# Handing over softmax maxima by groups of four heads in a block-sparse attention kernel

## The diff under test

The maxima are handed over for each group of four heads. All slots form one stream, four in every step: the last 24 slots of a unit's 72 are made in that unit's own steps 0 to 5, and the first 48 in steps 6 to 17 of the unit before. Ahead of the first unit stand 48 slots. Group 0 is handed over at step 15 of the unit before, group 1 at step 6 of the unit itself; in the first stretch the transpose of group 0 stands behind the 40th slot. VectorE forms the negated maxima a step before the transpose. The output of group 0 is turned at steps 11 and 12, where it was 16 and 17. Scores wait at steps 0 and 9, each for its own group.

```diff
-R0_MAX, R1_MAX = MAX_SLOTS // 2, MAX_SLOTS // 2
-R0_FIRST, R0_ROUND = R0_MAX + 1, R0_MAX + 5
+GROUP_SLOTS = MAX_SLOTS // 2
+PER_STEP = MAX_SLOTS // UNIT_STEPS
+FIRST_SLOTS, TURN_FIRST = GROUP_SLOTS + 12, GROUP_SLOTS + 4
+OWN_STEPS = (MAX_SLOTS - FIRST_SLOTS) // PER_STEP
+R0_FIRST, R0_ROUND = FIRST_SLOTS // 2 + 1, MAX_SLOTS // 2 + 6
...
-OUT_AT = UNIT_STEPS - 2
-PRIOR_OUT_AT = 2
-SHIFT_AT = UNIT_STEPS - 3
-
-PER_STEP = [4 if q - PRIOR_OUT_AT in (0, 1) else 5 for q in range(SHIFT_AT)]
...
+PRIOR_OUT_AT, OUT_AT = 2, STEPS + 2
+SHIFT_AT = {0: UNIT_STEPS - 3, 1: OWN_STEPS}
...
+def slots_of(q):
+    return range(FIRST_SLOTS + PER_STEP * q - (MAX_SLOTS if q >= OWN_STEPS else 0), FIRST_SLOTS + PER_STEP * (q + 1) - (MAX_SLOTS if q >= OWN_STEPS else 0))
...
# GpSimd
-            def shift_rows(b, hf, first=None):
+            def shift_rows(b, hf, g, used):
...
+                wait_apart(pool, work_used[0], used)
                 for part in range(2):
                     for e in range(2):
                         row = 64 * e + ROWS + part
-                        pool.dma_start(Qst[hf][row:row + 1, e, :, :].rearrange("o j (s q) -> o (j s) q", q=BLOCK),
-                                       mT[hf][64 * part:64 * part + 64, 64 * e:64 * e + 64]).then_inc(m_in[hf], 16)
+                        pool.dma_start(Qst[hf][row:row + 1, e, 2 * g:2 * g + 2, :].rearrange("o j (s q) -> o (j s) q", q=BLOCK),
+                                       mT[hf][g][32 * part:32 * part + 32, 64 * e:64 * e + 64]).then_inc(m_in[hf][g], 16)
...
# VectorE
-            def shift(uses, b, hf):
-                n = 2 * b + hf
+            def negate(uses, b, hf, g):
+                n = 2 * (2 * b + hf) + g
+                of = mx[:, 2 * g:2 * g + 2, :]
...
+            def keep_shift(uses, b, hf, g):
                 dve.wait_ge(work_full[0], uses.next(0))
-                dve.wait_ge(m_in[hf], 64 * b)
-                nc.vector.tensor_copy(mT[hf][:], WORK[0].bitcast(f16)[:, 0:P]).then_inc(work_used[0], 1)
+                need(dve, m_in[hf][g], 64 * b)
+                nc.vector.tensor_copy(mT[hf][g][:], WORK[0].bitcast(f16)[0:BLOCK, 0:P]).then_inc(work_used[0], 1)
...
-                for q in range(UNIT_STEPS + 1):
-                    if ahead:
-                        for i in range(TAKEN_BY[q], TAKEN_BY[q + 1]):
+                for q in range(UNIT_STEPS):
+                    if ahead or q < OWN_STEPS:
+                        for i in slots_of(q):
                             max_slot(uses, i)
+                    if q == OWN_STEPS - 1:
+                        negate(uses, b, hf, 1)
+                    if ahead and q == SHIFT_AT[0] - 1:
+                        negate(uses, *ahead, 0)
...
# TensorE
             def scores(b, hf, q, p):
                 R = 2 * b + hf
                 g, step = divmod(q, STEPS)
+                if step == 0 and p == 0:
+                    pe.wait_ge(m_in[hf][g], 64 * (b + 1))
...
-                for i in range(MAX_SLOTS):
-                    if i in (0, MAX_SLOTS // 2):
+                for i in range(FIRST_SLOTS):
+                    if i in (0, GROUP_SLOTS):
                         pe.wait_ge(stack_in[0][i > 0], 192)
+                    if i == TURN_FIRST:
+                        shift(uses, 0, 0, 0)
                     max_slot(uses, i, 0)
...
-                pe.wait_ge(m_in[hf], 64 * (b + 1))
                 for q in range(UNIT_STEPS + (0 if ahead else 1)):
-                    slots = iter(range(TAKEN_BY[q], TAKEN_BY[q + 1]) if ahead else ())
+                    mine = q < OWN_STEPS
+                    slots = iter(slots_of(q) if mine or ahead and q < UNIT_STEPS else ())
+                    of = (b, hf) if mine else ahead
...
-                    if q == SHIFT_AT and ahead:
-                        shift(uses, *ahead)
+                    if q == SHIFT_AT[1]:
+                        shift(uses, b, hf, 1)
+                    if q == SHIFT_AT[0] and ahead:
+                        shift(uses, *ahead, 0)
```

More of the change, by code:

```diff
@@ L35 @@
 MAX_SLOTS = HH * STEPS
-R0_MAX, R1_MAX = MAX_SLOTS // 2, MAX_SLOTS // 2
-R0_FIRST, R0_ROUND = R0_MAX + 1, R0_MAX + 5
+GROUP_SLOTS = MAX_SLOTS // 2
[3 more added lines that the diff above has]
+R0_FIRST, R0_ROUND = FIRST_SLOTS // 2 + 1, MAX_SLOTS // 2 + 6
 R0_BEFORE = R0_FIRST - 2
-R1_ROUND = R1_MAX
+R1_FIRST, R1_ROUND = FIRST_SLOTS // 2, MAX_SLOTS // 2
 PAIRS = HH // 2
@@ L43 @@
 BOTH = ROWS + 2
-OUT_AT = UNIT_STEPS - 2
-PRIOR_OUT_AT = 2
-SHIFT_AT = UNIT_STEPS - 3
-PER_STEP = [4 if q - PRIOR_OUT_AT in (0, 1) else 5 for q in range(SHIFT_AT)]
-TAKEN_BY = [min(sum(PER_STEP[:q]), MAX_SLOTS) for q in range(UNIT_STEPS + 2)]
-assert TAKEN_BY[SHIFT_AT] == MAX_SLOTS
+PRIOR_OUT_AT, OUT_AT = 2, STEPS + 2
+SHIFT_AT = {0: UNIT_STEPS - 3, 1: OWN_STEPS}
 ALL_TILES = BATCH * TILES
@@ L69, in max_part @@
     return (pair, j // 2, j % 2, j % 2) if j < 4 else (pair, j - 2, None, j % 2)
+def slots_of(q):
+    return range(FIRST_SLOTS + PER_STEP * q - (MAX_SLOTS if q >= OWN_STEPS else 0), FIRST_SLOTS + PER_STEP * (q + 1) - (MAX_SLOTS if q >= OWN_STEPS else 0))
 def work0_uses(ahead, what, j=0):
     def maxima(step):
-        return -(-TAKEN_BY[step + 1] // 2) if ahead else 0
-    shift = int(bool(ahead))
-    return {"prior_out1": maxima(PRIOR_OUT_AT + j) + j + 1, "shift": R0_MAX + 3, "out0": maxima(OUT_AT + j) + shift + j + 3, "out1": j + 5}[what]
+        return PER_STEP // 2 * (step + 1 if ahead else min(step + 1, OWN_STEPS))
+    if what == "prior_out1":
+        return maxima(PRIOR_OUT_AT + j) + j + 1
+    if what == "shift1":
+        return maxima(SHIFT_AT[1]) + 3
+    if what == "out0":
+        return maxima(OUT_AT + j) + j + 4
+    if what == "shift0":
+        return maxima(SHIFT_AT[0]) + 6
+    return maxima(UNIT_STEPS) + j + 6
 def need(engine, sem, value):
@@ L150, in program @@
             mx = sb("mx", [P, PAIRS, BLOCKS_OF_64 + 2])
-            mm = sb("mm", [P, P], f16)
-            mT = [sb(f"mT{i}", [P, P], f16) for i in range(2)]
+            mm = sb("mm", [P, 2, BLOCK], f16)
+            mT = [[sb(f"mT{i}_{g}", [BLOCK, P], f16) for g in range(2)] for i in range(2)]
             rcp = sb("rcp", [P, HALF, 4])
@@ L223, in program @@
         qk_stored, v_stored = sems("qk_stored", 2), sems("v_stored", 2)
-        stack_in, v_in, m_in = [sems(f"stack_in{i}_", 2) for i in range(2)], sems("v_in", 2), sems("m_in", 2)
+        stack_in, v_in, m_in = [sems(f"stack_in{i}_", 2) for i in range(2)], sems("v_in", 2), [sems(f"m_in{i}_", 2) for i in range(2)]
         st_full, exped, pv_done = sems("st_full", 2), sems("exped", 2), sems("pv_done", 3)
@@ L377, in _ @@
                 rsqrt(b, 1)
-            def shift_rows(b, hf, first=None):
-                R = 2 * b + hf - 1
-                wait_apart(pool, work_used[0], R0_BEFORE + R0_ROUND * R + work0_uses(True, "shift") if first is None else R0_FIRST)
+            def shift_rows(b, hf, g, used):
+                wait_apart(pool, work_used[0], used)
                 for part in range(2):
@@ L398, in unit @@
                     add_group(*prior, 1, [before + work0_uses(ahead, "prior_out1", j) for j in range(2)])
+                shift_rows(b, hf, 1, before + work0_uses(ahead, "shift1"))
+                add_group(b, hf, 0, [before + work0_uses(ahead, "out0", j) for j in range(2)])
                 if ahead:
-                    shift_rows(*ahead)
-                add_group(b, hf, 0, [before + work0_uses(ahead, "out0", j) for j in range(2)])
-                if not ahead:
+                    shift_rows(*ahead, 0, before + work0_uses(ahead, "shift0"))
+                else:
                     add_group(b, hf, 1, [before + work0_uses(ahead, "out1", j) for j in range(2)])
-            rounds(pool, lambda: shift_rows(0, 0, first=True), unit)
+            rounds(pool, lambda: shift_rows(0, 0, 0, TURN_FIRST // 2 + 1), unit)
             def norm_scale(n, turn, var, mv, var_eps, rs, ready):
@@ L726, in max_slot @@
                 nc.vector.tensor_reduce(mx[:, pair, col:col + 1], WORK[r][:, 0:width], AX.X, ALU.max).then_inc(work_used[r], 1)
-            def shift(uses, b, hf):
-                n = 2 * b + hf
-                dve.wait_ge(work_used[0], uses.base[0] + uses.n[0])
-                dve.wait_ge(work_used[1], uses.base[1] + uses.n[1])
-                nc.vector.tensor_tensor(mx[:, :, 0:2], mx[:, :, 0:2], mx[:, :, BLOCKS_OF_64:BLOCKS_OF_64 + 2], ALU.max).then_inc(dve_step, 1)
+            def negate(uses, b, hf, g):
+                n = 2 * (2 * b + hf) + g
+                of = mx[:, 2 * g:2 * g + 2, :]
+                for r in range(2):
+                    dve.wait_ge(work_used[r], uses.base[r] + uses.n[r])
+                nc.vector.tensor_tensor(of[:, :, 0:2], of[:, :, 0:2], of[:, :, BLOCKS_OF_64:BLOCKS_OF_64 + 2], ALU.max).then_inc(dve_step, 1)
                 dve.wait_ge(dve_step, 3 * n + 1)
-                hi, lo = (mm[:, 64 * k:64 * k + 64].rearrange("p (j s) -> p j s", s=BLOCKS_OF_64) for k in range(2))
```

(52 more changed lines are left out.)

## The computation

```python
x = x + attention(layernorm(x))        # 4 batches, 1024 tokens, 16 heads of 16, blocks of 64
x = x + cross_attention(layernorm(x))  # 77 keys
x = x + mixture_of_experts(layernorm(x))   # 8 experts, top 2, and a shared one

# attention, per batch and head, for a block l of 64 queries:
#   first and last block:      all 1024 keys
#   second, second-to-last:    four blocks of 64 keys
#   others:                    key blocks 0, l-1, l, l+1 and the last one
#   out = softmax(q @ k.T / 4) @ v
```

## Where the time went without the edit

| what | value |
|---|---|
| profiled execution | 1065.11 us |
| its span | 1063.4 us |
| PE (TensorE matmul) busy | 841.4 us, 79% |
| DVE (VectorE) busy | 653.9 us, 61% |
| ACT (ScalarE) busy | 452.0 us, 43% |
| POOL (GpSimd) busy | 323.5 us, 30% |
| maxima on DVE (L726), 576 of them | 278.7 us, 524 ns each |
| mean granted TensorE clock | 0.895 |

### Its profile

One profiled execution on the slowest core, in us unless ns is written; L12 is line 12 of the kernel. 1 busy time (PEld: TensorE's weight loads), 2 busy tenths in 40 slices (PEclk: granted clock), 3 DMA queues, 4 the chain that ended last, 5 costly groups with the idle time before them and its releaser, 6 DMA issues.

```text
span 1063.4 us, 31141 instructions
## 1 busy us (share of the span) xinstructions
PE 841.4 (79%) x11038; PEld 593.4 (56%) x11039; DVE 653.9 (61%) x1468; ACT 452.0 (43%) x787; POOL 323.5 (30%) x313
## 2 busy tenths in 40 slices
PE   2998676888887888788887676785299679999992
PEld 1564332555554454445555465674189558888881
DVE  5662576767675767667671267674856436666662
ACT  1331201554544354545557434443144235555551
POOL 5100000010101010100101226445277706677766
PEclk9999895999998999989999867765599979999997
DMA  5648600122131212131300299222243275566752
GB/s 159 202 149 198 218 2 2 28 56 50 42 69 42 45 41 68 38 72 33 76 3 4 79 300 255 79 99 70 96 166 118 104 251 93 99 107 115 116 93 25
DMA packets 106119, 102.68 MB, mean 97 GB/s; under 512 B 12403, under 2 KB 95552, under 8 KB 105872
## 3 DMA queue, kind: packets, MB, share of 16 engines
q1 hardware_dynamic: 90384, 83.65, 28.0%
q0 software_dynamic: 15616, 17.36, 9.1%
HBM read 46.93 MB, written 47.06 MB: 88 GB/s over the span
## 4 chain that ended last, share of the span: by engine, by line
PE 60%; DVE 16%; issue 8%; SPq 6%; DMA 4%; POOL 3%; ACT 2%; DVEq 0%; ACTq 0%; POOLq 0%
PE banks L1446 14%; PE banks L1238 9%; DVE mx L726 8%; PE banks L1459 7%; PE banks L1191 5%; PE banks L1161 4%; SPq L607 3%; PE banks L1192 3%; PE banks L1426 2%; PE banks L1187 2%; PE banks L1213 2%; SPq L551 2%; PE banks L1211 2%; DMA q_stack<-mT 2%; PE banks L1167 2%
## 5 line engine op out<-in xcount | busy, mean ns | idle before, releaser
L726 DVE TENSOR_REDUCE mx<-banks 128x1 f32<-128x320 f32 (+2 forms) x576 | 278.7, 524 | 102.4 <-PE banks L1192 56.9
L1031 ACT ACTIVATE probs<-banks 128x640 f32<-128x640 f32 (+1 forms) x288 | 207.3, 773 | 222.8 <-PE banks L1219 159.0
L1446 PE MATMUL banks<-xT,w_hi 128*128 128x256 f16 x896 | 160.8, 278 | 3.0 <-DVE xT L987 1.0
L1238 PE MATMUL banks<-probs,v 128*32 128x128 f32 (+2 forms) x3840 | 132.7, 274 | 3.9 <-issue 3.0
L1446 PE MATMUL banks<-xT,w_lo 128*128 128x256 f16 x448 | 124.4, 278 | 0.0
L386 POOL DMA_DIRECT2D q_stack<-mT x32 | 17.4, 550 | 344.7 <-DVE mT L742 344.5
L1191 PE MATMUL banks<-k_stack,q_stack 128*64 128x128 f16 x768 | 87.9, 242 | 31.8 <-DVE mx L726 28.6
L1238 PEld LDWEIGHTS banks<-probs,v 128*32 128x32 f32 x3840 | 90.9, 111 | 34.1 <-issue 9.8
L1446 PEld LDWEIGHTS banks<-xT,w_hi 128*128 (+1 forms) x896 | 89.2, 100 | 17.1 <-issue 4.7
L1101 ACT CAST xT<-banks 128x512 f16<-128x512 f32 x56 | 32.8, 586 | 135.7 <-PE banks L1426 135.7
L1191 PEld LDWEIGHTS banks<-k_stack,q_stack 128*64 128x64 f16 x768 | 42.0, 108 | 85.3 <-DVE mx L726 50.7
(11 more groups left out here) (185 smaller groups left out, 1510.4 us busy)
## 6 DMA issues: line engine op xcount, KB each, us to landing
slots<-blank SPq DMA_DIRECT2D x10, 1060.0 KB, 15.7
w_raw<-in_w_all SPq DMA_DIRECT2D x9, 768.0 KB, 5.7
k_stack<-qk_parts SPq DMA_DIRECT2D x96, 64.0 KB, 2.2
q_stack<-qk_parts SPq DMA_DIRECT2D x96, 64.0 KB, 2.2
blk_rows<-slots SPq DMA_DIRECT2D x20, 265.0 KB, 3.1
w_raw<-slots SPq DMA_DIRECT2D x20, 265.0 KB, 3.2
v_rows<-v_out SPq DMA_DIRECT2D x16, 272.0 KB, 4.0
v<-v_rows SPq DMA_DIRECT2D x8, 544.0 KB, 4.4
```

Source lines behind the costliest of these rows:

```text
L726: nc.vector.tensor_reduce(mx[:, pair, col:col + 1], WORK[r][:, 0:width], AX.X, ALU.max).then_inc(work_used[r], 1)
L1031: nc.scalar.activation(probs[q % 3][:, 2 * p:2 * p + 2, 0:width], ST[p][:, :, 0:width], ACT.Exp, scale=SCALE).then_inc(exped[p], 1)
L1238: last = nc.tensor.matmul(PO[32 * k:32 * k + 32, bank, at:at + tokens.stop - tokens.start], V[hf][:, which, key_tile, h * VW:h * VW + 32], ...
L1446: last = nc.tensor.matmul(ps[:, base + r, GROUP * m:GROUP * m + GROUP], w[:, e, which, c, P * m:P * m + P], (x_lo if lo else x_hi)[r][:, c ...
```

## Expected

VectorE was taken to set the pace ahead of the first unit, TensorE inside units, stopped by a few handovers of maxima. 13 + 4 + 7 + 5 + 4 - 6 - 1 = 26 us off 1067.39 gave 1041 us, range 1028 to 1053.

## Timing with the edit

Change in run time: -1.3%.

The kernel takes 1052.53 us (median of 4, 1048.46 to 1053.54), against 1065.81 us before (median of 4, 1064.13 to 1068.4). The ratio is 0.9866, 95% interval 0.9829 to 0.9903: 1.3% faster, 13.3 us. The profiled execution after the change took 1048.46 us, with a span of 1046.4 us against 1063.4, so the two traces differ by 17.0 us. Ratios, here and in the experiments, are of fast runs: one of the four with both handovers early (1067.91 us) and one of the seven before (1247.2 us) ran slow as a whole, at a lower granted clock.

The account below looks back on a forecast made before the run.

Parts of the forecast that it names:

- First stretch: Ahead of the first unit, paced by VectorE: 24 slots fewer at 0.54 us each, 13 us off, plus the first handover.
- the covered first handover: End of the first stretch: eight slots behind the first transpose cover about 4 of TensorE's 4.78 us idle.
- Pace inside the units: Every step: four slots instead of five, two before and two behind the value products, spare bank waits, about 4 us.
- Waits at later unit starts: Later unit starts: scores waited 8.7 us for the maxima's DMA; slots in steps 15 to 17 bring 7 back.
- 5 us more from the clock: Two later unit starts where the clock fell after the stop: without it 2.5 us back at each.
- The last unit: Last unit takes over the 24 slots at about 0.2 us each; with some waiting, 6 us put back.
- 1 us for all second handovers: Second handover inside each unit, at step 6, has two steps to land; 1 us charged in all.
- Sixteen late handovers as the way to a slower kernel: Sixteen handovers instead of eight, some 3 us late, cost 2 to 3 us each: about 1074 us; slower had chance 0.05.

Follow-up runs that it names:

- the four experiments: Against the kernel before: group 1 handed over earlier, 60 slots ahead (1052.7 us); both groups earlier (1055.28); batch loop written out (1040.07); one slot before value products, three behind (1091.49).

## Review

### Why the prediction was right in its direction and twice too large

The main cause of the measured gain is that VectorE's work on the maxima no longer stands alone on the path: ahead of the first unit, where 48 slots (the products for the maxima) are made instead of 72, 50.75 us became 33.82, and inside the seven units that follow, 386.24 us became 373.73, since TensorE there meets a free bank more often (waits for one fell from 45.7 to 31.6 us) and ordinary units no longer start with a wait for their maxima. Against this the last unit grew from 39.17 to 50.44 us. Range and direction held: 1041 us was forecast, with 1028 to 1053, and 1052.53 came, 13.3 us off where 26 had been expected. The range held by 0.5 us, less than the 5 us between the runs, and with two terms too small and one too large; that it held is in part luck.

- **First stretch, 17 us off expected (24 slots and the covered first handover): right.** The traces show 16.9. Slots there still come in pairs, every 1.07 us before and 1.08 after, set by VectorE.
- **Pace inside the units, 4 us off expected: the mechanism was right, the size too small.** The seven units fell by 12.5 us. The waits at the unit starts went from 13.0 to 8.5 us, which leaves about 8 us for the pace. That the order of the slots does it was shown by moving one slot of each step from before the value products to behind them: same instructions, 1091.49 us, 39 us slower than the change. Three slots in a row on two banks make TensorE wait; before the change there were such triples in the steps with five. The turn-outs of group 0 moved at the same time, and no run separates what they did to the pace.
- **Waits at later unit starts, 7 us off expected, and 5 us more from the clock: this is the step that failed.** The waits named the DMA of the maxima, and its landing was taken for the cause of all of them. At ordinary units it was, and there the wait went away. At the two largest stops of later units, where the loop over batches jumps back, it was not alone: TensorE stopped there for 2.98 and 4.30 us before, and for 3.37 and 3.79 after. Before the change the DMA and the jump lay over each other there (at the first one the last DMA landed at 338.44 us, a packet of code at 337.28, and TensorE went on at 339.16). With the same maxima handed over two steps earlier, all their DMAs issued 7 us ahead of the stop, it stopped for 3.72 and 3.52 us. With the loop written out, the stops fell to 0.17 us and nothing, the steps behind them ran at a granted clock of 1.00 (2.4 GHz) where the change shows 0.57, and the kernel took 1040.07 us, 12.5 less. In the stop at each of ten such jumps, in five traces, one 16 KB packet of instructions is fetched, and TensorE goes on 1.7 to 1.9 us after it has landed. The 5 us for the clock did not come back either: behind the two jumps the first nine steps still took 3.6 and 3.7 us more than the 25.5 of most other units, where it had been 3.1 and 3.3, now for a second stop of 2.2 us each and the rest at half clock. By the sum, the start waits gave 4.5 us instead of 12 with the clock.
- **The last unit, 6 us added for 24 slots: the price of a slot was right, a wait was overlooked.** Its first nine steps took 24.90 us where it was 16.83. Without a wait of 2.72 us that is 5.35 us for 24 slots, 0.22 us each, as forecast (the forecast's window for the last unit, 565.2 to 607.0, ran past the end of attention at 602.2, but TensorE was busy for 29.55 us in the right one too). But in the last unit no slots of a next unit follow step 6, so steps 7 and 8 are short again, and the handover of the second group came 2.72 us late. The clock behind it was 0.50 (1.2 GHz), and the second half took 3.2 us more, 25.54 against 22.34. The forecast had charged 1 us for all second handovers, because it counted two full steps behind each. With group 1 handed over at step 3 (and 12 of the slots moved ahead of the first unit), that wait was gone, the clock 1.00, and the last unit took 41.4 us. The 12 slots cost 7.3 us in the first stretch, so this kernel took 1052.7 us, as the change.
- **Sixteen late handovers as the way to a slower kernel: it did not happen.** In the ordinary units the DMAs were covered, and only two waits for them were left, at the start and in the middle of the last unit, 4.1 us together.

The remaining gap between 17.0 us in the traces and 13.3 in the medians is no more than the spread of the runs. The profiled execution after the change was the fastest of its four.

So the net gain of moving the 24 slots alone was small: about 13 us at 0.54 us a slot in the first stretch, less the 11.3 us that they and their handover cost in the last unit. The covered first handover (4 us), the pace of the units (8 us) and the waits that went at ordinary unit starts (4.5 us) carried the gain.

### What to carry to other kernels

A wait that names a DMA at a unit's start may have another one hidden right behind it, as the jump's fetch of code was here; where some starts stop for longer than others although their DMAs were issued at the same step, see first whether they are the ones where a loop jumps back. With two banks in rotation, two pieces between longer runs of other work waited little here and a third in a row up to 0.5 us each time: spread them evenly over all steps, the last ones included. A hand-over that leans on filler work to cover its latency is bare wherever that filler ends, as in the last unit of a pipeline.

### What was not expected of the hardware

- The jump back of a loop whose turn takes 109 us (319.11 to 428.59) stopped TensorE for 3.4 to 3.8 us, and once more for 2.1 to 2.2 us soon behind; the granted clock in the first 7.9 us after it was 0.57. In the stop one 16 KB packet of instructions is fetched (in 0.9 to 1.2 us in nine of ten jumps, 2.1 in the other), and TensorE goes on 1.7 to 1.9 us after it has landed. Writing the loop out took 13.5 us off the seven units.
- Small waits were enough for the clock in one kernel: with the maxima of both groups handed over earlier, at steps 13 and 3, the clock fell inside ordinary units (0.56 over 6 us), after waits of 0.24 and 0.87 us among the turn-outs, and half a unit took 28.1 us. With the second group's handover alone moved to step 3 the waits there were 0.23 and 0.41 us, the clock stayed at 1.00, and it took 25.4. What exactly lets the clock fall there stays open.
- The part behind attention, untouched by the change and the same 2738 matrix products in every trace, took 461.2 us before, 460.5 after, and 466.3, 454.6, 468.9 and 467.4 in the four experiments, at a mean granted clock of 0.81 to 0.83. A difference of a few microseconds between two kernels can be read from the units in their traces and not from single times.
